# Six row buffers, a piece-wise weight stream and an earlier tile table in the expert stage of a gated cross-attention block

## The chip, the core and the metric

One NeuronCore of one Trainium2 chip. The metric is the device time of one execution in microseconds. PE is TensorE, DVE is VectorE, ACT is ScalarE, POOL is GpSimd, SP is SyncE.

## The reference, cut to what matters

```
x = x + tanh(g_xattn) * perceiver_attention(ctx_1024, layernorm(x), mask)
h = layernorm(x)                                   # 3584 rows of 256
bids = sigmoid(h @ conf_w.T + conf_b) * wealth     # 8 experts
top 2 of bids per row, weights = softmax of the two bids
ffn(e) = (silu(h @ gate_w[e].T) * (h @ up_w[e].T)) @ down_w[e].T    # 256 -> 1024 -> 256
x = x + tanh(g_ffn) * sum over the two chosen experts of weight * ffn(e)(h)
```

Inputs are float32. The routing of these inputs, worked out from the reference, is very uneven: sorted by size, the eight experts take 3583, 3288, 290, 3, 1, 1, 1 and 1 rows.

## The kernel before

The first stage (attention, 32 batches) ends with each row's normed copy scattered to a region of `routed_rows` in DRAM for each of its two experts. The second stage, which the change is about, walks over 63 tiles of 128 rows. The experts are sorted by size at run time; the n-th of them is called place n. With the counts above, place 0 has tiles 0 to 27, place 1 has 28 to 53, place 2 has 54 to 56, and places 3 to 7 have the tiles 57, 58, 59, 60 and 61; tile 62 is empty and counts as place 7.

**A tile.** POOL loads 128 rows into a buffer `xt` (line 553), PE transposes it (`tile_T`, line 1581), ACT and DVE split it into two float16 halves `xT` (high by ACT, line 848, low by DVE, line 1316). PE forms gate and up products in two halves of 512 columns (`gate_up`), ACT takes silu (line 854), DVE multiplies (`gated`, line 1326), the second half is transposed (`act_T`, line 1616), and both are split (`act_hi`, line 864, `act_lo`, line 1332). PE makes the down product `yP`, DVE weighs it into `ysb` (`weigh`, line 1339) and POOL adds its rows to `out` by an indirect DMA (`add_tile`, line 604). PE's order in step t, written out by hand, is: first half of gate and up for tile t, act_T of tile t-1, tile_T of tile t+1, second half of gate and up, down of tile t-1, then `weights_there` for the place of tile t+1. All five engines run the 64 steps unrolled, each in its own hand-written order, and meet at semaphores.

**POOL's order.** In step t, POOL waits until the add of tile t-2 has landed (`s_add`), loads tile t+2 into `xt[(t+2) % 4]`, which held tile t-2, and issues the add of tile t-1:

```
if holds(t, 2, NT):
    pool.wait_ge(s_add, t * 16 - 16)
if holds(t, AHEAD - 2, NT - 3):
    load_tile(t + 2, (k + 2) % 4)
...
add_tile(t - 1, (k - 1) % 4)
```

**Experts' weights.** An expert is 3 MB of float32. It is loaded into `raw` in six pieces of 512 KB, ACT sums its squares (`expert_squares`, line 802), a scale comes from them (PE, DVE, POOL), and ACT and DVE write a high and a low float16 half of each piece into `W2` (`expert_hi`, line 812; `expert_lo`, line 1181). One expert is done in every five steps (SPAN = 5), so that place p is split in steps 5(p-1) to 5(p-1)+4. `W2` has four slots and one spare slot. Places 0 to 3 go to the slots; places 4 to 7 are written in the spare slot, put to DRAM (`split_experts`, 3 MB, line 818, one DMA on ACT's queue), and loaded back by SP (`load_place`, line 404, four DMAs of 768 KB, all issued before the wait for them) into slot n % 4 once place n-4 has had its last tile:

```
sp.wait_ge(s_wput, ...)      # it was put to DRAM
sp.wait_ge(s_down, last + 1) # the slot's old place has had its last tile
load_place(n)                # and waits until all of it has landed
```

So place 5 can be loaded only after tile 53, place 6 after tile 56 and place 7 after tile 57, and SP loads them one after the other. PE waits in `weights_there` at the end of the step before the place's first tile.

**The tile table** (`tile_table`, 22 short instructions of DVE, lines 1114 and 1369 to 1388) gives each tile its place and its row. It stands behind DVE's step 0.

Of the kernel before, what the change touches and what calls it, by code (L numbers as in the profile page):

```python
# [5 lines left out]
F32 = mybir.dt.float32  # L6
# [4 lines left out]
ALU = mybir.AluOpType  # L11
# [3 lines left out]
P = 128  # L15
B, S, D = 32, 112, 256
# [11 lines left out]
E, I = 8, 1024  # L28
# [11 lines left out]
SLOTS = 4  # L40
# [7 lines left out]
NT = (2 * TOK + E * (P - 1)) // P  # L48
XROWS = E * CAP + P
XW = D + 2  # L50
WCOL = 3 * KD * I
WG, WU, WD = 0, KD * I, 2 * KD * I
PIECES = 6
PCOL = WCOL // PIECES
AHEAD = 4
assert AHEAD * P * E <= 2 * (TOK - 8 * S)
RELOADS = 4
TURNED = (1,)
X_TOP = 2.0 ** 10
A_TOP = 2.0 ** -21  # L60
SPAN = 5
assert all(SPAN * p < -(-2 * (TOK - 8 * S) * p // (E * P)) for p in range(1, E))

ORDER = (0, 1, 2, 3, 4, 5, 6, 7)
# [18 lines left out]
def build(nc, x, ctxt, mask, scal, lnw, wqkv, wout, confw, confbw, wffn, out):  # L83
# [4 lines left out]
    with ctx:  # L88
        def sem(name):
            return ctx.enter_context(nc.semaphore(name))  # L90

        def sb(name, shape, dt, stack=ctx):
            return stack.enter_context(nc.sbuf_tensor(name, shape, dt))
# [37 lines left out]

        first_f = sb("first_f", [1, AHEAD], F32)
        first_i = sb("first_i", [1, AHEAD], I32)
        xt = [sb(f"xt{i}", [P, XW], F32) for i in range(AHEAD)]
        x1 = [sb(f"x1_{i}", [S, D], F32) for i in range(2)]
        filled = sb("filled", [S, E], F32)
        first_pref = sb("first_pref", [S, E], F32)
# [150 lines left out]
        s_whi, s_wlo, s_wput, s_there = sem("s_whi"), sem("s_wlo"), sem("s_wput"), sem("s_there")  # L288

        s_order, s_padr, s_tab, s_tabch, s_padw = [sem(n) for n in ("s_order", "s_padr", "s_tab", "s_tabch", "s_padw")]  # L290
        s_xt = [sem(f"s_xt{i}") for i in range(4)]
        s_xtp, s_xthi, s_xtlo, s_gu, s_silu, s_act = [sem(n) for n in (
            "s_xtp", "s_xthi", "s_xtlo", "s_gu", "s_silu", "s_act")]
        s_at, s_athi, s_atlo, s_down, s_yw, s_add = [sem(n) for n in (
# [7 lines left out]
        def apart(eng):  # L302

            eng.sem_inc(s_carry, 1)

        def holds(b, lo, hi):

            return lo <= b <= hi if isinstance(b, int) else True
# [24 lines left out]
        def piece_cols(c):  # L333
            return slice(c * PCOL, (c + 1) * PCOL)
# [4 lines left out]
        def _(sp):  # L339
# [60 lines left out]
            def load_place(n):  # L400

                step_ = WCOL // RELOADS
                for c in range(RELOADS):
                    sp.dma_start(W2[:, n % SLOTS, :, c * step_:(c + 1) * step_],
                                 wsp[n - SLOTS, :, :, c * step_:(c + 1) * step_]).then_inc(s_there, 16)
                sp.wait_ge(s_there, 16 * RELOADS * (n + 1))

# [10 lines left out]
            for n in range(SLOTS, E):  # L418

                last = sp.value_load(tile_end_i[0:1, n - SLOTS:n - SLOTS + 1], min_val=0, max_val=NT)  # L420
                sp.wait_ge(s_wput, 16 * (n - SLOTS + 1))
                sp.wait_ge(s_down, last + 1)
                apart(sp)
                load_place(n)
# [4 lines left out]
        def _(pool):  # L429
# [77 lines left out]
                apart(pool)  # L507
                nc.gpsimd.tensor_tensor(epow[:, :], ebound[:, :], minus_half[:, 0:3], ALU.pow).then_inc(s_epow, 1)  # L508

            def load_raw(p, some):  # L510

                e = pool.value_load(order_i[0:1, p:p + 1], min_val=0, max_val=E - 1)
                for c in some:
                    pool.wait_ge(s_wlo, (p - 1) * PIECES + c + 1)
                    apart(pool)
                    pool.dma_start(raw[:, piece_cols(c)],
                                   wffn[bass.ds(e, 1), :, piece_cols(c)].rearrange("a p c -> (a p) c")).then_inc(s_rawp[c], 16)

            def scatter(n, half):

                pool.wait_ge(s_slots, n + 1)
# [78 lines left out]
            def add_tile(t, k):  # L600

                pool.wait_ge(s_yw, t + 1)
                apart(pool)
                pool.indirect_dma_start(out[:, :], bass.IndirectOffsetOnAxis(ap=xt[k][:, D:D + 1].bitcast(I32), axis=0),  # L604
                                        ysb[k % 2][:, :], None, compute_op=ALU.add).then_inc(s_add, 16)

            def step(t, k):

                if holds(t, 2, NT):
                    pool.wait_ge(s_add, t * 16 - 16)  # L610
                    apart(pool)
                if holds(t, AHEAD - 2, NT - 3):
                    load_tile(t + 2, (k + 2) % 4)
                p = t // SPAN + 1
                if p < E and t % SPAN == 3:
                    expert_pow(p)
                if holds(t, 1, NT):
                    add_tile(t - 1, (k - 1) % 4)
                if p < E - 1 and t % SPAN == 4:
                    load_raw(p + 1, range(0, 3))  # L620
                if 2 <= p < E and t % SPAN == 0:
                    load_raw(p, range(3, PIECES))

            pool.wait_ge(s_tab, 1)
            pool.wait_ge(s_scat[0], 64 * QUADS)
# [12 lines left out]
        def _(act):  # L638
# [165 lines left out]
            def expert_hi(p, c):  # L804

                if c == 0:
                    act.wait_ge(s_esc, p + 1)
                    if p == 0:
                        act.wait_ge(s_pv, H * (B - 1))
                    if p > SLOTS:  # L810
                        act.wait_ge(s_wput, 16 * (p - SLOTS))
                nc.scalar.activation(W2[:, in_place(p), 0, piece_cols(c)], raw[:, piece_cols(c)], ACT.Copy,
                                     scale=escale[:, c // 2:c // 2 + 1]).then_inc(s_whi, 1)

            def put_place(p):

                act.wait_ge(s_wlo, (p + 1) * PIECES)
                act.dma_start(wsp[p - SLOTS, :, :, :], W2[:, SLOTS, :, :]).then_inc(s_wput, 16)

            for part in range(2):  # L820
                norm_rows(0, 0, part)
# [44 lines left out]
            def step(t, k):  # L866
                q = k % 2
                if t < NT:
                    if t == 3:
                        act.wait_ge(s_tab, 1)  # L870
                    place = place_of(t)
                    silu(t, 0, place)
                if t > 0:
                    act_hi(t - 1, 1 - q, 1)
                if t < NT - 1:
                    tile_hi(t + 1, 1 - q)
                if t < NT:
                    if 0 not in TURNED:
                        act_hi(t, q, 0)
                    silu(t, 1, place)  # L880
                    if 0 in TURNED:
                        act_hi(t, q, 0)
                p, j = t // SPAN + 1, t % SPAN
                if p < E:
                    if j < 3:
                        for c in (2 * j, 2 * j + 1):
                            expert_squares(p, c)
                    else:
                        for c in range((j - 3) * 3, (j - 2) * 3):
                            expert_hi(p, c)  # L890
                if SLOTS < p <= E and j == 0:
                    put_place(p - 1)

            tile_hi(0, 0)
            for t in range(NT + 1):
# [3 lines left out]
        def _(dve):  # L899
# [435 lines left out]
            def weigh(t, k, place):  # L1335

                dve.wait_ge(s_down, t + 2)
                need(dve, s_add, (t - 1) * 16)
                nc.vector.tensor_scalar(ysb[k % 2][:, :], yP, xt[k][:, D + 1:D + 2], constant(place, 1), ALU.mult, ALU.mult).then_inc(s_yw, 1)  # L1339

            def step(t, k, place, last_place):
                q = k % 2
                p, j = t // SPAN + 1, t % SPAN
                if t < NT:
                    gated(t, 0, place)
                if t > 0:
                    act_lo(t - 1, 1 - q, 1)
                if t < NT - 1:
                    tile_lo(t + 1, 1 - q)
                if t < NT and 0 not in TURNED:  # L1350
                    act_lo(t, q, 0)
                if p < E and j == 3:
                    expert_bound(p, bP)
                if t < NT:
                    gated(t, 1, place)
                    if 0 in TURNED:
                        act_lo(t, q, 0)
                if p < E and j == 3:
                    expert_scale(p)
                if t > 0:  # L1360
                    weigh(t - 1, (k - 1) % 4, last_place)
                if p < E and j >= 3:
                    for c in range((j - 3) * 3, (j - 2) * 3):
                        expert_lo(p, c)

            def tile_table():
# [21 lines left out]
                nc.vector.tensor_scalar(t_row_i[:, :], t_row[:, :], float(E * CAP), None, ALU.min).then_inc(s_tab, 1)  # L1388

            tile_lo(0, 0)  # L1390
            place = None
            for t in range(NT + 1):
                last_place, place = place, None if t == NT else place_of(t)
                step(t, t % 4, place, last_place)
                if t == 0:
                    tile_table()

        @block.tensor
        def _(pe):
# [175 lines left out]

            def tile_T(t, k):

                pe.wait_ge(s_xt[k], t // 4 * 16 + 16 if isinstance(t, int) else (t - k) * 4 + 16)
                need(pe, s_xtlo, t)
                for i in range(KD):  # L1580
                    last = nc.tensor.transpose(xP[:, i, :], xt[k][:, i * P:(i + 1) * P], ident[:, :])  # L1581
                last.then_inc(s_xtp, 1)
# [52 lines left out]
            def step(t, k, byte, last_byte):  # L1635
# [4 lines left out]
                if t > 0:  # L1640
                    act_T(t - 1, 1)
                if t < NT - 1:
                    tile_T(t + 1, (k + 1) % 4)
                if t // SPAN + 1 < E and t % SPAN == 3:
                    expert_sums(t // SPAN + 1, bP)
                if t < NT:
# [58 lines left out]
```

## Time and profile before

| | |
|---|---|
| median of three runs | 1494.72 us (1493.54 to 1495.35) |
| the profiled execution's own time | 1497.75 us |
| its span | 1496.1 us |
| mean granted clock of TensorE | 0.975 |
| share of the span that PE, DVE, ACT, POOL are busy | 91%, 69%, 62%, 32% |

The span is 1.65 us shorter than the execution's own time and the median is 3.03 us below that. The expert stage runs from about 880 us to the end. In the rows below, L1406 is the line of the one helper that issues all products, so that groups are told apart by their tiles: `gP<-xT,W` x24 is the first product of a tile's step and marks the step's start, `yP<-W,aT` x24 is the down product.

### The profile page before, as it was taken

The numbers are of one execution on the slowest core, as the hardware profiler recorded it, in microseconds if no ns is written. First come the engines' busy times: TensorE is split into PE (matmuls) and PEld (weight loads), VectorE is DVE, ScalarE is ACT, GpSimd is POOL, SyncE is SP. The second block draws the span as 40 slices with busy tenths as digits, with TensorE's granted clock in tenths as the row PEclk, the third lists the DMA queues.
The fourth block names the chain that finished last, engine by engine and source line by source line (L and its number), as shares of the span: only waits on it lengthen the run. The fifth ranks groups of instructions, "written<-read, shape, count | busy, mean of one in ns | idle before, by whom it ended". The sixth has DMA issues, their size and how long they took to land. (4 is left out here: it accounts for less than half of the span.)

```text
span 1496.1 us, 41585 instructions
## 1 busy us (share of the span) xinstructions
PE 1367.3 (91%) x13880; PEld 973.6 (65%) x13880; DVE 1036.2 (69%) x2552; ACT 931.4 (62%) x1940; POOL 475.7 (32%) x644
## 2 busy tenths in 40 slices
PE   1999999999999999999999769999988899999986
PEld 1466666666666666666666547777766677778765
DVE  4688889898898998988987866555653553344332
ACT  4687878787878787878777845655554442332221
POOL 4323233324325234243341323333332321222221
PEclk9999999999999999999999869999999999999998
DMA  4010101111102011111112162344525832111461
GB/s 119 21 40 25 41 25 52 38 40 38 52 22 66 24 45 45 29 49 39 38 37 96 40 208 60 84 114 114 178 59 184 277 99 41 31 32 33 115 195 19
DMA packets 52178, 107.16 MB, mean 72 GB/s; under 512 B 10704, under 2 KB 32592, under 8 KB 51472
## 3 DMA queue, kind: packets, MB, share of 16 engines
q0 software_dynamic: 20448, 43.13, 11.7%
q1 hardware_dynamic: 29824, 46.70, 9.9%
q10 hardware_dynamic: 1712, 14.70, 2.7%
q8 instruction: 127, 2.08, 0.6%
q14 instruction: 67, 0.55, 0.1%
HBM read 69.16 MB, written 35.34 MB: 70 GB/s over the span
## 5 line engine op out<-in xcount | busy, mean ns | idle before, releaser
L854 ACT ACTIVATE sg<-gP,consts 128x512 f32<-128x512 f32 x126 | 86.2, 685 | 260.3 <-PE uP L1406 260.3
L1326 DVE SCALAR_TENSOR_TENSOR act_h<-uP,consts,sg 128x512 f32<-128x512 f32 x126 | 94.5, 750 | 219.6 <-ACT sg L854 219.5
L1406 PE MATMUL fP<-zTs,ws 128*128 128x112 f16 (+1 forms) x1536 | 220.2, 294 | 10.7 <-POOL zTs L485 8.9
L708 ACT ACTIVATE pr<-ms,nmax 112x488 f32<-112x488 f32 x256 | 179.0, 699 | 16.5 <-DVE nmax L962 14.9
L1406 PE MATMUL fP<-ws,zTs 128*128 128x512 f16 x768 | 187.0, 380 | 0.4 <-DVE kT L952 0.2
L962 DVE CUSTOM_DVE_ANT_0 ms<-simP,madd,sim_undo 112x488 f32<-112x488 f32 x256 | 184.2, 719 | 2.9 <-DVE placed L1131 0.6
L1406 PE MATMUL yP<-W,aT 128*128 (+1 forms) x1512 | 177.4, 275 | 8.1 <-DVE aT L1332 8.1
L1406 PEld LDWEIGHTS fP<-zTs,ws 128*128 128x128 f16 x1536 | 109.7, 99 | 101.6 <-issue 37.3
L1406 PEld LDWEIGHTS yP<-W,aT 128*128 128x128 f16 x1512 | 148.3, 99 | 42.2 <-issue 10.0
L968 DVE SCALAR_TENSOR_TENSOR pT<-ptP,pT 122x448 f16<-122x448 f32 x256 | 158.0, 617 | 21.0 <-ACT pT L715 20.1
L604 POOL DMA_INDIRECT out<-ysb,xt x63 | 105.3, 1672 | 203.5 <-DVE ysb L1339 189.6
L715 ACT ACTIVATE pT<-ptP 122x448 f16<-122x448 f32 x256 | 137.7, 538 | 39.2 <-PE ptP L1464 38.1
L1406 PE MATMUL oP<-v,pT 122*128 122x64 f16 x3072 | 133.2, 194 | 21.7 <-DVE pT L968 18.9
L1464 PE MATMUL ptP<-ident,pr 112*122 112x112 f32 x1024 | 141.6, 260 | 0.5 <-DVE filled L1073 0.5
L1406 PEld LDWEIGHTS oP<-v,pT 122*128 122x128 f16 x3072 | 122.2, 98 | 29.8 <-DVE pT L968 29.8
L1464 PEld LDWEIGHTS ptP<-ident,pr 112*122 112x122 f32 x1024 | 114.3, 139 | 25.2 <-issue 1.2
L485 POOL TENSOR_TENSOR zTs<-zT,zTs 128x1200 f16<-128x1200 f32 x32 | 79.2, 2474 | 157.3 <-ACT zTs L689 157.2
L1406 PEld LDWEIGHTS fP<-ws,zTs 128*128 128x128 f16 x768 | 68.0, 98 | 82.0 <-issue 14.4
L1454 PE MATMUL simP<-kT,qT 64*128 64x488 f16 x768 | 101.5, 368 | 11.8 <-DVE nmax L962 8.5
L553 POOL DMA_DIRECT2D xt<-routed_rows x63 | 35.7, 567 | 232.3 <-issue 211.1
L952 DVE SCALAR_TENSOR_TENSOR v<-fP,v 122x512 f16<-122x512 f32 x128 | 88.3, 690 | 27.0 <-ACT v L701 25.8
L952 DVE SCALAR_TENSOR_TENSOR kT<-fP,kT 128x488 f16<-128x488 f32 x128 | 84.8, 663 | 31.7 <-ACT kT L701 31.5
(218 smaller groups left out, 2549.4 us busy)
## 6 DMA issues: line engine op xcount, KB each, us to landing
raw<-wffn POOLq DMA_DIRECT2D x36, 512.0 KB, 6.7
split_experts<-W ACTq DMA_DIRECT2D x4, 3072.0 KB, 10.6
W<-split_experts SPq DMA_DIRECT2D x16, 768.0 KB, 8.4
xc<-ctxt SPq DMA_DIRECT2D x32, 375.0 KB
xt<-routed_rows POOLq DMA_DIRECT2D x63, 129.0 KB, 2.4
raw<-wffn SPq DMA_DIRECT2D x12, 512.0 KB, 7.7
xl<-x SPq DMA_DIRECT2D x32, 112.0 KB
xres<-x SPq DMA_DIRECT2D x32, 112.0 KB, 4.6
```

The source lines that it names most:

```text
L485: nc.gpsimd.tensor_tensor(zTs[p][:, 1, :, :], zT[:, :, :], zTs[p][:, 0, :, :], ALU.subtract).then_inc(s_zsplit, 1)
L604: pool.indirect_dma_start(out[:, :], bass.IndirectOffsetOnAxis(ap=xt[k][:, D:D + 1].bitcast(I32), axis=0), ysb[k % 2][:, :], None, compute ...
L708: nc.scalar.activation(pr[h % 2][:, :], ms[h % 2][:, :], ACT.Exp, bias=nmax[p][:, h:h + 1], scale=-1.0, accum_out=rsum[p][:, h:h + 1]).the ...
L715: nc.scalar.activation(pT[h % 2][:, 0, :, 0:S], ptP[h % 2][0:KR, :, 0:S], ACT.Copy, scale=P_TOP).then_inc(s_pthi, 1)
L854: nc.scalar.activation(sg[i][:, :], gP[i][:, :], ACT.Silu, scale=constant(place, 0)).then_inc(s_silu, 1)
L952: nc.vector.scalar_tensor_tensor(out=o, in0=i, scalar=1.0 / TOP, in1=hi, op0=ALU.mult, op1=ALU.subtract).then_inc(s_plo, 1)
L962: nc.vector.tensor_tensor_reduce(out=ms[h % 2][:, :], in0=simP[h % 2][0:S, 0:NK], in1=madd[p][:, :], scale=sim_undo[0:S, 0:1], scalar=3.0e ...
L968: nc.vector.scalar_tensor_tensor(out=pT[h % 2][:, 1, :, 0:S], in0=ptP[h % 2][0:KR, :, 0:S], scalar=P_TOP, in1=pT[h % 2][:, 0, :, 0:S], op0 ...
L1326: nc.vector.scalar_tensor_tensor(out=act_h[i][:, :], in0=uP[i][:, :], scalar=constant(place, 2), in1=sg[i][:, :], op0=ALU.mult, op1=ALU.mu ...
L1406: last = nc.tensor.matmul(o, lhs(k, a), rhs(k, c), start=n == 0, stop=n == len(todo) - 1)
L1454: last = nc.tensor.matmul(simP[i][:, 0:NK], qT[p][r, a, h // 2, :], kT[p][r, c, h // 2, :], start=t == 0, stop=t == len(PARTS) - 1)
L1464: last = nc.tensor.transpose(ptP[h % 2][0:KR, c, 0:S], pr[h % 2][:, c * KR:(c + 1) * KR], ident[0:S, 0:S])
```

## The change

- Rows have six buffers `xt` instead of four. POOL loads tiles 4 and 5 in its step 0, and tile t+4 in step t.
- The loads of `raw` for places 2 to 7 move from POOL's queue to ACT's queue, one piece at a time, and the put of a place becomes six puts of one piece (512 KB each). ACT issues them behind its work of the steps 4, 0 and 1 of a span, two pieces in each, each piece after a wait for its low half.
- ACT's sums of squares move from two pieces in each of the steps 0, 1, 2 to three in each of the steps 1 and 2.
- DVE's low halves move from three in step 3 and three in step 4 to 2, 3 and 1 in the steps 3, 4 and 0; one of those of step 4, and that of step 0, stand ahead of `weigh`.
- SP reloads a place in eight pieces of 384 KB instead of four of 768 KB, and waits before each piece until the one before has landed.
- The tile table moves from behind DVE's step 0 to ahead of it.

```diff
-RELOADS = 4
+XT_BUFS = 6
+RELOADS = 8
+SQUARES_AT = {1: (0, 1, 2), 2: (3, 4, 5)}
+HI_AT = {3: (0, 1, 2), 4: (3, 4, 5)}
+LO_EARLY = {4: (2,), 0: (5,)}
+LO_LATE = {3: (0, 1), 4: (3, 4)}
+FREE_AT = {4: (0, 1), 0: (2, 3), 1: (4, 5)}
...
                 for c in range(RELOADS):
+                    sp.wait_ge(s_there, 16 * (RELOADS * n + c))
                     sp.dma_start(W2[:, n % SLOTS, :, c * step_:(c + 1) * step_],
                                  wsp[n - SLOTS, :, :, c * step_:(c + 1) * step_]).then_inc(s_there, 16)
...
-                sp.wait_ge(s_wput, 16 * (n - SLOTS + 1))
+                sp.wait_ge(s_wput, 16 * PIECES * (n - SLOTS + 1))
...
-                if holds(t, AHEAD - 2, NT - 3):
-                    load_tile(t + 2, (k + 2) % 4)
+                if t == 0:
+                    for n in range(AHEAD, XT_BUFS):
+                        load_tile(n, n)
+                if 2 <= t < NT - 4:
+                    load_tile(t + 4, (t + 4) % XT_BUFS)
...
-                if p < E - 1 and t % SPAN == 4:
-                    load_raw(p + 1, range(0, 3))
-                if 2 <= p < E and t % SPAN == 0:
-                    load_raw(p, range(3, PIECES))
...
-                act.wait_ge(s_wlo, (p + 1) * PIECES)
-                act.dma_start(wsp[p - SLOTS, :, :, :], W2[:, SLOTS, :, :]).then_inc(s_wput, 16)
+            def put_piece(p, c):
+                act.wait_ge(s_wlo, p * PIECES + c + 1)
+                act.dma_start(wsp[p - SLOTS, :, :, piece_cols(c)], W2[:, SLOTS, :, piece_cols(c)]).then_inc(s_wput, 16)
+            def next_raw(p, c):
+                e = act.value_load(order_i[0:1, p:p + 1], min_val=0, max_val=E - 1)
+                act.wait_ge(s_wlo, (p - 1) * PIECES + c + 1)
+                act.dma_start(raw[:, piece_cols(c)],
+                              wffn[bass.ds(e, 1), :, piece_cols(c)].rearrange("a p c -> (a p) c")).then_inc(s_rawp[c], 16)
...
+                done = p if j == SPAN - 1 else p - 1
+                if j in FREE_AT and 1 <= done < E:
+                    for c in FREE_AT[j]:
+                        if done + 1 < E:
+                            next_raw(done + 1, c)
+                        if done >= SLOTS:
+                            put_piece(done, c)
...
             tile_lo(0, 0)
+            tile_table()
...
-                if t == 0:
-                    tile_table()
```

## Rows read from the trace of the kernel before

**Rows 1.** The page, part 1: busy time and share by engine.

```profile
PE 1367.3 (91%) x13880; PEld 973.6 (65%) x13880; DVE 1036.2 (69%) x2552; ACT 931.4 (62%) x1940; POOL 475.7 (32%) x644
```

**Rows 2.** Waits of PE, 875 to 1496 us: total us, times, longest.

```profile
PE xP L1581 <- DMA xt<-routed_rows: 24.3, 10, 5.1
PE yP L1406 <- DVE aT L1332: 8.1, 9, 2.9
```

**Rows 3.** Timeline, steps 0 and 1: start us, us, engine, line, op, tiles, [idle before].

```profile
878.91 0.42 DVE L1316 SCALAR_TENSOR_TENSOR xT<-xP,xT 128x256 f16<-128x256 f32 x1
...
884.62 0.75 DVE L1326 SCALAR_TENSOR_TENSOR act_h<-uP,consts,sg 128x512 f32<-128x512 f32 x1 [5.30 <-ACT sg L854]
...
886.52 1.50 PE L1406 MATMUL gP<-xT,W 128*128 128x128 f16 x24
...
888.11 0.14 DVE L1114 TENSOR_TENSOR counts<-filled,reg_off 1x8 f32<-1x8 f32 x1
...
894.00 0.18 DVE L1388 TENSOR_SCALAR t_row_i<-t_row 1x64 int32<-1x64 f32 x1
...
895.49 4.46 PE L1406 MATMUL yP<-W,aT 128*128 128x256 f16 x24 [2.88 <-DVE aT L1332]
...
899.74 1.55 PE L1406 MATMUL gP<-xT,W 128*128 128x128 f16 x24
```

**Rows 4.** Timeline, step 22, in which PE waits longest for rows.

```profile
1072.56 1.64 POOL L604 DMA_INDIRECT out<-ysb,xt  x1 [3.52 <-DVE ysb L1339]
...
1079.55 1.50 PE L1406 MATMUL gP<-xT,W 128*128 128x128 f16 x24
...
1084.40 1.06 ACT L802 ACTIVATE junk<-raw 128x1024 bf16<-128x1024 f32 x1 [5.55 <-DMA raw<-wffn]
...
1084.70 0.55 POOL L553 DMA_DIRECT2D xt<-routed_rows  x1 [8.85 <-issue]
...
1088.36 0.69 PE L1581 MATMUL xP<-ident,xt 128*128 128x128 f32 x2 [5.11 <-DMA xt<-routed_rows]
...
1096.79 1.50 PE L1406 MATMUL gP<-xT,W 128*128 128x128 f16 x24
```

**Rows 5.** A stretch of step 22: busy us (instructions) by engine, granted clock, DMA share, GB/s.

```profile
1088.40:1094.00 5.60, 5.60 (x15) 2.23 (x16) 1.12 (x2) 0.90 (x2) 0.57 (x1) 0.50 0.15 34
```

**Rows 6.** Timeline, first and last start of 16 steps, 38 to 54.

```profile
1252.20 1.50 PE L1406 MATMUL gP<-xT,W 128*128 128x128 f16 x24
...
1391.69 1.50 PE L1406 MATMUL gP<-xT,W 128*128 128x128 f16 x24
```

**Rows 7.** Timeline, starts of the steps 55 and 61.

```profile
1400.83 1.50 PE L1406 MATMUL gP<-xT,W 128*128 128x128 f16 x24
...
1462.52 1.50 PE L1406 MATMUL gP<-xT,W 128*128 128x128 f16 x24
```

**Rows 8.** Timeline of SP's queue: the reloads of places 5 and 7.

```profile
1401.09 0.52 SPq L404 DMA_DIRECT2D W<-split_experts  x1
...
1402.96 0.76 SPq L404 DMA_DIRECT2D W<-split_experts  x1
...
1444.03 2.69 SPq L404 DMA_DIRECT2D W<-split_experts  x4
```

**Rows 9.** DMA issues of short windows: KB, us from issue to landing.

```profile
W<-split_experts SPq DMA_DIRECT2D x1, 768.0 KB, 4.9
...
W<-split_experts SPq DMA_DIRECT2D x1, 768.0 KB, 10.6
...
raw<-wffn SPq DMA_DIRECT2D x1, 512.0 KB, 4.0
...
xt<-routed_rows POOLq DMA_DIRECT2D x1, 129.0 KB, 2.4
```

**Rows 10.** DVE's low halves, and ACT's put: ns min/median/max.

```profile
L1181 DVE SCALAR_TENSOR_TENSOR W<-raw,escale,W x48: 1274/1278/1286, 855.8 to 1222.9; 128x1024 f16<-128x1024 f32 x48
...
L818 ACTq DMA_DIRECT2D split_experts<-W x4: 331/335/346, 1072.4 to 1226.6; - x4
```

More of the change, by code:

```diff
@@ L133, in build @@
         first_i = sb("first_i", [1, AHEAD], I32)
-        xt = [sb(f"xt{i}", [P, XW], F32) for i in range(AHEAD)]
+        xt = [sb(f"xt{i}", [P, XW], F32) for i in range(XT_BUFS)]
         x1 = [sb(f"x1_{i}", [S, D], F32) for i in range(2)]
@@ L290, in build @@
         s_order, s_padr, s_tab, s_tabch, s_padw = [sem(n) for n in ("s_order", "s_padr", "s_tab", "s_tabch", "s_padw")]
-        s_xt = [sem(f"s_xt{i}") for i in range(4)]
+        s_xt = [sem(f"s_xt{i}") for i in range(XT_BUFS)]
         s_xtp, s_xthi, s_xtlo, s_gu, s_silu, s_act = [sem(n) for n in (
@@ L508, in expert_pow @@
                 nc.gpsimd.tensor_tensor(epow[:, :], ebound[:, :], minus_half[:, 0:3], ALU.pow).then_inc(s_epow, 1)
[L510 to L517, printed above, removed]
             def scatter(n, half):
@@ L604, in add_tile @@
                 pool.indirect_dma_start(out[:, :], bass.IndirectOffsetOnAxis(ap=xt[k][:, D:D + 1].bitcast(I32), axis=0),
-                                        ysb[k % 2][:, :], None, compute_op=ALU.add).then_inc(s_add, 16)
+                                        ysb[t % 2][:, :], None, compute_op=ALU.add).then_inc(s_add, 16)
             def step(t, k):
@@ L617, in step @@
                 if holds(t, 1, NT):
-                    add_tile(t - 1, (k - 1) % 4)
-                if p < E - 1 and t % SPAN == 4:
-                    load_raw(p + 1, range(0, 3))
-                if 2 <= p < E and t % SPAN == 0:
-                    load_raw(p, range(3, PIECES))
+                    add_tile(t - 1, (t - 1) % XT_BUFS)
             pool.wait_ge(s_tab, 1)
@@ L810, in expert_hi @@
                     if p > SLOTS:
-                        act.wait_ge(s_wput, 16 * (p - SLOTS))
+                        act.wait_ge(s_wput, 16 * PIECES * (p - SLOTS))
                 nc.scalar.activation(W2[:, in_place(p), 0, piece_cols(c)], raw[:, piece_cols(c)], ACT.Copy,
                                      scale=escale[:, c // 2:c // 2 + 1]).then_inc(s_whi, 1)
-            def put_place(p):
-                act.wait_ge(s_wlo, (p + 1) * PIECES)
-                act.dma_start(wsp[p - SLOTS, :, :, :], W2[:, SLOTS, :, :]).then_inc(s_wput, 16)
+            def put_piece(p, c):
[6 more added lines that the diff above has]
+                              wffn[bass.ds(e, 1), :, piece_cols(c)].rearrange("a p c -> (a p) c")).then_inc(s_rawp[c], 16)
             for part in range(2):
@@ L883, in step @@
                 p, j = t // SPAN + 1, t % SPAN
[L884 to L892, printed above, removed]
+                if p < E and j in SQUARES_AT:
+                    for c in SQUARES_AT[j]:
+                        expert_squares(p, c)
+                if p < E and j in HI_AT:
+                    for c in HI_AT[j]:
+                        expert_hi(p, c)
+                done = p if j == SPAN - 1 else p - 1
[5 more added lines that the diff above has]
+                            put_piece(done, c)
             tile_hi(0, 0)
@@ L1338, in weigh @@
                 need(dve, s_add, (t - 1) * 16)
-                nc.vector.tensor_scalar(ysb[k % 2][:, :], yP, xt[k][:, D + 1:D + 2], constant(place, 1), ALU.mult, ALU.mult).then_inc(s_yw, 1)
+                nc.vector.tensor_scalar(ysb[t % 2][:, :], yP, xt[t % XT_BUFS][:, D + 1:D + 2], constant(place, 1), ALU.mult, ALU.mult).then_inc(s_yw, 1)
             def step(t, k, place, last_place):
@@ L1359, in step @@
                     expert_scale(p)
+                done = p - 1 if j == 0 else p
+                if 1 <= done < E and j in LO_EARLY:
+                    for c in LO_EARLY[j]:
+                        expert_lo(done, c)
                 if t > 0:
                     weigh(t - 1, (k - 1) % 4, last_place)
-                if p < E and j >= 3:
-                    for c in range((j - 3) * 3, (j - 2) * 3):
+                if p < E and j in LO_LATE:
+                    for c in LO_LATE[j]:
                         expert_lo(p, c)
@@ L1576, in tile_T @@
             def tile_T(t, k):
-                pe.wait_ge(s_xt[k], t // 4 * 16 + 16 if isinstance(t, int) else (t - k) * 4 + 16)
+                pe.wait_ge(s_xt[k], t // XT_BUFS * 16 + 16)
                 need(pe, s_xtlo, t)
@@ L1642, in step @@
                 if t < NT - 1:
-                    tile_T(t + 1, (k + 1) % 4)
+                    tile_T(t + 1, (t + 1) % XT_BUFS)
                 if t // SPAN + 1 < E and t % SPAN == 3:
```

## The prediction

> **What bounds the kernel now.** I read the page's first part, then the waits of PE over the expert stage, then the timeline step by step. PE is busy for 91% of the span and no other engine for over 69% [rows 1], so what PE does not wait for costs little. An undisturbed step takes (1391.69 - 1252.20) / 16 = 8.72 us [rows 6]. From step 1 at 886.52 to step 55 at 1400.83 there are 54 steps in 514.3 us [rows 3, 7]; at 8.72 they would take 470.9, so 43.4 us are lost there. From 1400.83 to step 61 at 1462.52 six steps take 61.7 us where 52.3 would do [rows 7]: 9.4 more. From there to the end of the span, 1496.1, it is 33.6 us. PE's idle time has two main names [rows 2]: it waits for a tile's rows ten times, 24.3 us, and for DVE's low halves nine times, 8.1 us.
>
> **How a wait for rows arises.** In step 22 the add issued at 1072.56 lands so late that POOL issues the next load of rows only at 1084.70, 12.1 us later; PE sits idle for 5.11 us, and the step takes 1096.79 - 1079.55 = 17.24 us [rows 4]. That is 8.72 + 5.11 + 3.4: the last part is the clock, since PE's granted clock was 0.50, its lower level (1.2 of 2.4 GHz), for some 5.6 us after the idle time [rows 5]. The same pattern stands behind the other nine waits, seven of them before 1400.83.
>
> **Six buffers, raw and puts off POOL's queue.** The load of tile t+4 is now issued in step t rather than that of t+2, after the same wait. That is two steps, 17.4 us, more lead. The longest wait was 5.11 us [rows 4], so all ten should go, with their clock. The add may then take two steps before DVE waits for `ysb`, and 12.1 us is less than 17.4.
>
> **Tile table.** It runs from 888.11 to 894.18, 6.07 us of DVE, and PE waits 2.88 us for the low half behind it; then the down product takes 4.46 us [rows 3]. The step takes 899.74 - 886.52 = 13.22 us, 4.5 over 8.72. Moved to 879.33, behind the first `xT`, it ends at 885.40. DVE had idled until 884.62 there, so `gated` is 0.78 us late, the next `xT` is ready at about 886.6, and PE wanted it at 886.52. The 4.5 us are gained and 0.1 lost.
>
> **Split steps.** From 899.74 to 1079.55, 20 steps took 8.99 us each [rows 3, 4], 0.27 over 8.72; a part of that are short waits for DVE, which had three low halves of 1.28 us in one step [rows 10] and has two now. Of 34 such steps' 9.2 us I let about half, 4.5, stay. So of the 43.4 us, 38.9 go and step 55 begins at 1361.9. ACT gains no work but up to twelve DMA issues per place, 0.34 us each by its put [rows 10], twice that where the piece needs more descriptors: some 2.6 us behind 3.7 us of squares (three of 1.06 [rows 4] and their readout). It has some 5 us free in a step, and raw 4 and 5, issued at the end of step 1, have about 5 us before their squares. I count nothing for it; if that cover fails, see the fourth rival.
>
> **The reload.** This is the part with a loss. Before, four DMAs of 768 KB were in flight together: issued from 1401.09, the last at 1402.96 landed 10.6 us later, 12.5 us for 3 MB [rows 8, 9]. Now there is only one of 384 KB in flight, and its whole latency is paid eight times. No row shows 384 KB alone. Bounds: 129 KB take 2.4 us, 768 KB take 4.9 [rows 9]. Between them by size: 2.4 + (384 - 129) / (768 - 129) x 2.5 = 3.4; from 129 and 512 KB (4.0) it is 3.5. I take 3.5 and 0.1 from landing to the next issue: 3.6 us a piece, 28.8 a place. The ends are 2.4 and 4.9; the nearest, 512 KB with others behind it, is 4.0.
>
> What that costs hangs on the routing. Place 5 can be loaded only after tile 53, that is from 1361.9 = T on, place 6 after 56, place 7 after 57, while PE wants them at the ends of the steps 58, 59 and 60: T + 34.9, T + 43.6 and T + 52.3. Place 5 is there at T + 28.8, in time. Place 6 follows it on SP and is there at about T + 58: PE stands still for 14 us. Place 7 is there at T + 24 x 3.6 + 1.0 (two waits and register loads between places, 0.5 each) = T + 87.4: PE stands still for another 20 us. Before, the same three reloads were through in time or nearly (the last began at 1444.03, [rows 8]), and step 61 began at T + 61.7. Place 4's reload has some 30 steps and costs nothing however slow.
>
> The Trainium skill's page "DMA: Bandwidth & Descriptors", section "Anatomy of one DMA", puts a single DMA at about 2.0 us plus its bytes over 436 GB/s, of which most of the 2.0 us is the wait for the write's receipt. By its figure, fitted for GpSimd's queue, a piece is 2.9 us, an estimate, and the sum below would be 24 x 0.6 = 14 us less.
>
> **Sum.** T 1361.9 + 86.4 + 1.0 + 3.4 (clock after the stall, as in step 22) + 33.6 = 1486.3 for a span of 1496.1: 9.8 less, of which 38.9 are gained ahead of tile 54 and 29.1 given back behind it. The execution's own time of 1497.75 would be 1487.9, and the median of the runs, 1494.72, becomes 1484.9.
>
> **Rivals.**
> 1. A reload piece costs 4.2 us (as 512 KB, and a little for the wait, or more because its runs are shorter): 24 x 0.6 = 14.4 more, 1499.3, slower. For it: the 4.0 of rows 9; against: it is the larger piece with others behind it. It decides from 3.6 + 9.8 / 24 = 4.0 us on.
> 2. A piece costs near the small end, 3.0: 24 x 0.6 less, 1470.5. For it: 129 KB take 2.4 [rows 9]. The page above speaks for this one.
> 3. The reload isn't late at all (the eight pieces are in flight together after all, or the places are needed later): T + 52.3 + 33.6 = 1447.8, a median of 1446.4. Against: the wait is for the piece before, written out.
> 4. The gain ahead of tile 54 is half lost, since ACT comes late to silu behind its DMA issues and waits for pieces: 21 steps (three of each of seven places) by 1 us, about 1505. For it: ACT did wait 5.55 us for a piece in step 22 [rows 4]; against: two steps rather than one now lie between most pieces' load and use.
>
> **How the numbers follow.** My forecast, pieces of 3.3 to 3.95 us and a gain of 35 to 42 ahead, 0.54: its own range is 1476 to 1494. Rival 1 0.20, rival 2 0.11, rival 3 0.03, rival 4 0.12. The range for 8 in 10 reaches from 1469 (rival 2) to 1502 (rival 1). A change of under 0.2%, 3 us, can hardly be told from none. Faster: the forecast without its upper edge (0.50), rivals 2 and 3 (0.14): 0.64. Within 0.2%: the edges of the forecast and of rival 1, 0.11. Slower: 0.25.
>
> **What the profile of the changed kernel would show.** PE's waits for `xt` gone; step 1 of 8.7 us; step 55 near 1362; SP's issues of the reload one every 3.6 us, 24 of them without a gap from step 55 on; in steps 59 and 60 PE idle for some 14 and 20 us with nothing but the reload's landing behind it; then a few us at the lower clock. The forecast is wrong if the spacing of SP's issues is beyond 3.3 to 4.0 us, or if step 55 begins later than 1368.

## The result, and the profile after

| | before | changed |
|---|---|---|
| median (lowest to highest, runs) | 1494.61 us (1491.73 to 1495.51, 8) | 1502.53 us (1498.02 to 1504.66, 8) |
| span of the profiled execution | 1496.1 us | 1500.9 us |
| start of step 55 | 1400.83 | 1373.51 |
| from there to the start of step 61 | 61.7 us | 94.5 us |
| from there to the end | 33.6 us | 32.9 us |

The changed kernel is slower: ratio 1.0053, 95% interval 1.0039 to 1.0066. 1485 us had been forecast, with a range up to 1502.0; the median lies above both. The profile shows a gain and a loss that nearly cancel, in the two places that were foretold: the gain was smaller than forecast and the loss larger.

The waits of PE over the expert stage of the changed kernel (total us, times, longest), beside [rows 2]:

```profile
PE gP L1417 <- DMA W<-split_experts: 40.2, 2, 21.1
PE yP L1417 <- DVE aT L1340: 9.3, 5, 2.3
```

All ten waits for rows are gone. In their place stand two waits for reloaded weights, 40.2 us. The timeline of PE at the steps that answer to [rows 3] (1 and 2), [rows 4] (22 and 23) and [rows 7] (55, 60 and 61):

```profile
887.66 1.50 PE L1417 MATMUL gP<-xT,W 128*128 128x128 f16 x24
896.21 1.50 PE L1417 MATMUL gP<-xT,W 128*128 128x128 f16 x24
...
1072.91 1.50 PE L1417 MATMUL gP<-xT,W 128*128 128x128 f16 x24
1081.44 4.45 PE L1417 MATMUL yP<-W,aT 128*128 x24 [2.26 <-DVE aT L1340]
...
1373.51 1.50 PE L1417 MATMUL gP<-xT,W 128*128 128x128 f16 x24
...
1435.95 2.74 PE L1417 MATMUL gP<-xT,W 128*128 128x128 f16 x24 [19.09 <-DMA W<-split_experts]
...
1468.01 2.74 PE L1417 MATMUL gP<-xT,W 128*128 128x128 f16 x24 [21.09 <-DMA W<-split_experts]
```

Step 1 takes 8.55 us instead of 13.22. Step 22 takes 12.81 us, from 1072.91 to 1085.72, instead of 17.24: the 5.11 us of waiting for rows are gone, but 2.26 us of waiting for DVE's low half are new, and the down product behind them takes 4.45 us instead of the 2.78 of other steps, at a mean granted clock of 0.60 from 1081.44 to 1085.70. From step 1 to step 55 it is 485.9 us instead of 514.3. Then come the two long waits. The start of the chain that ended last, from step 55 on, says what they wait for (start us, us, what):

```profile
1373.78 3.49 DMA W<-split_experts
1377.29 3.78 DMA W<-split_experts
1381.08 4.07 DMA W<-split_experts
1385.16 5.37 DMA W<-split_experts
...
1394.13 4.50 DMA W<-split_experts
...
1402.37 3.89 DMA W<-split_experts
1406.28 0.27 SPq L427
...
1406.98 3.44 DMA W<-split_experts
...
1443.53 5.66 DMA W<-split_experts
...
1449.20 4.14 DMA W<-split_experts
...
1464.35 3.49 DMA W<-split_experts
```

Twenty-four pieces follow each other from 1373.78 to 1467.84. Within a place nothing but 0.02 us lies between them; between two places the register load and waits take 0.7 us (1406.26 to 1406.98). Nineteen pieces take 3.4 to 3.9 us, 3.6 in the mean, and the other five 4.07, 4.14, 4.50, 5.37 and 5.66. Over all 24 it is (1468.01 - 1373.51) / 24 = 3.94 us each, the two gaps included.

Where ACT comes late in step 22, its own timeline shows (ACTq is its queue's issuing):

```profile
1073.55 1.06 ACT L799 ACTIVATE junk<-raw 128x1024 bf16<-128x1024 f32 x1
1074.28 0.35 ACTq L821 DMA_DIRECT2D raw<-wffn  x1
...
1074.68 0.91 ACTq L815 DMA_DIRECT2D split_experts<-W  x1
1076.31 0.34 ACTq L821 DMA_DIRECT2D raw<-wffn  x1
1076.69 0.82 ACTq L815 DMA_DIRECT2D split_experts<-W  x1
1079.12 0.69 ACT L858 ACTIVATE sg<-gP,consts 128x512 f32<-128x512 f32 x1 [4.42 <-issue]
```

The last square ends at 1074.61 and silu begins at 1079.12, though its product was ready near 1075.8. The four issues take 2.42 us, 0.33 of them while the square still runs. Between them and after them ACT's queue shows gaps: 0.72 us ahead of the third issue, where the kernel loads a register, and 1.61 us from the end of the last issue (1077.51) to silu, which the trace doesn't explain.

### The profile page after: what moved, and what is told of

It is laid out like the page before. It is cut to its first block and busy times, and to the rows that moved or that the text cites. A ratio compares the mean times of both kernels' runs of the same rounds, so it can differ in the third digit from the quotient of the medians.

```text
span 1500.9 us, 41659 instructions
## 1 busy us (share of the span) xinstructions
PE 1358.6 (91%) x13880; PEld 975.0 (65%) x13880; DVE 1035.3 (69%) x2552; ACT 932.7 (62%) x1940; POOL 455.1 (30%) x608
## 5 line engine op out<-in xcount | busy, mean ns | idle before, releaser
L1417 PE MATMUL oP<-v,pT 122*128 122x64 f16 x3072 | 133.5, 194 | 20.4 <-DVE pT L976 17.6
L1417 PEld LDWEIGHTS oP<-v,pT 122*128 122x128 f16 x3072 | 122.5, 98 | 28.8 <-DVE pT L976 28.8
L1417 PE MATMUL gP<-xT,W 128*128 128x128 f16 x1512 | 99.2, 224 | 41.8 <-DMA W<-split_experts 40.2
L1417 PEld LDWEIGHTS gP<-xT,W 128*128 (+1 forms) x1512 | 93.5, 100 | 44.8 <-issue 42.7
```

The costliest lines, as they stand in the source:

```text
L1417: last = nc.tensor.matmul(o, lhs(k, a), rhs(k, c), start=n == 0, stop=n == len(todo) - 1)
```

## The experiments

Each run's median stands beside runs of the kernel before on the same chip. The experiments 1 to 4 share one chip, 5 to 8 a second and 9 and 10 a third, on which the kernel before took 1494.2, 1492.75 and 1491.7 us; between these groups a difference of 2 or 3 us says little. "Open" means that no reload piece waits for the one before it.

**1. Four open pieces.** The reload as it was before; all else as changed.

```diff
-RELOADS = 8
+RELOADS = 4
...
-                    sp.wait_ge(s_there, 16 * (RELOADS * n + c))
```

> The changed kernel with the reload of the kernel before: four pieces of 768 KB, no wait between them. Theory (the serial reload makes the whole loss at the end): no wait of PE for W; step 61 begins at step 55 + 52.3 us, not + 94.5, step 55 stays near 1373.5, and the span is about 1373.5 + 52.3 + 33 = 1459, some 42 us below the changed kernel's 1500.9 (ratio to the kernel before 0.976). Rival (3 MB in flight at once delays the adds and rows, as it did before): one or two waits of PE for xt of 2 us and the clock behind them, 1465 or more.

Measured: 1459.42 us, ratio 0.9769 (0.9741 to 0.9798), span 1457.1. No wait of PE for W, none for xt. Starts of the steps 55 and 61:

```profile
1372.62 1.50 PE L1416 MATMUL gP<-xT,W 128*128 128x128 f16 x24
...
1424.94 2.03 PE L1416 MATMUL gP<-xT,W 128*128 128x128 f16 x24
```

52.3 us, as expected. The reload's manner alone costs 1500.9 - 1457.1 = 43.8 us of span, and the rest of the change together is worth some 35 us (1494.2 - 1459.42).

**2. Eight open pieces.** Only the line with the wait is taken out.

> The changed kernel with eight pieces of 384 KB, but all eight in flight: the number of pieces is kept, only the wait between them goes. Theory (the wait costs, not the size of the pieces): as with four open pieces, span about 1459, a place landing some 12.5 us after its first issue. Rival (small pieces are slow by themselves, 3.8 us each whatever is in flight): the span stays near 1500.

Measured: 1461.78 us, ratio 0.9792 (0.9761 to 0.9823), span 1459.5. The number of pieces costs at most a little: PE waits once for W, 3.4 us before step 61, and step 61 begins 55.6 us after step 55. The places 6 and 7 took 13.4 and 15.0 us from first issue to landing, somewhat more than the 12.5 expected. It is the wait between pieces that costs.

**3. Four pieces with the wait.** RELOADS = 4, the wait kept.

> The changed kernel with four pieces of 768 KB and the wait for the piece before. Theory (each piece pays a fixed latency of some 2.6 us beside 1.2 us for 384 KB): 5.0 to 5.2 us a piece, place 7 there at step 55 + 12 x 5.1 + 1 = 62 us, span near 1373.5 + 62 + 33.5 = 1469. Rival (the time goes by bytes alone): 9 MB take the same 91 us and the span stays near 1500.

Measured: 1474.07 us, ratio 0.9863 (0.9833 to 0.9893), span 1472.9. The four pieces of place 6 and the first of place 7 in the chain that ended last, and the start of step 61:

```profile
1400.30 4.98 DMA W<-split_experts
1405.30 4.87 DMA W<-split_experts
1410.18 4.63 DMA W<-split_experts
1414.83 4.63 DMA W<-split_experts
1420.17 5.20 DMA W<-split_experts
```

```profile
1439.69 2.74 PE L1417 MATMUL gP<-xT,W 128*128 128x128 f16 x24 [9.56 <-DMA W<-split_experts]
```

A piece of 768 KB takes 4.8 us in the mean of the eight in the chain, one of 384 KB 3.86 (the chain above without its two gaps, 94.06 - 1.4, over 24): doubling the bytes adds 0.9 us, so some 2.9 us of each piece don't depend on its size. With the nineteen shorter pieces alone, 3.6 us, it is 1.2 and 2.4 us. So this part is an estimate from two sizes, 2.4 to 2.9 us. The rival, time by bytes, would have left the span at 1500. Step 61 began 65.6 us after step 55, not 62: I had left out that place 5 is through before place 6's slot is free at 1400.3, so only eight of the twelve pieces stand on the path.

**4. The serial reload alone**, put into the kernel before.

```diff
-RELOADS = 4
+RELOADS = 8
...
                 for c in range(RELOADS):
+                    sp.wait_ge(s_there, 16 * (RELOADS * n + c))
```

> The kernel before with only one part of the change: eight pieces of 384 KB, each after a wait for the one before. Theory (this part alone costs at the end, whatever is ahead): step 55 stays near 1400.8, step 61 begins 94 us later instead of 61.7, span near 1400.8 + 94 + 33 = 1528, ratio 1.021. Rival (smaller pieces leave room for the adds and take away the waits for xt near the end, which pays for them): within 1% of the kernel before.

Measured: 1531.0 us, ratio 1.0245 (1.0212 to 1.0277), span 1530.0. Step 55 at 1402.52, step 61 at 1494.67, 92.2 us later. The three serial reloads take about as long whatever is ahead of them (94.5 us in the changed kernel). What they cost differs: 92.2 - 61.7 = 30.5 us here, 94.5 - 52.3 = 42.2 us in the changed kernel, since the kernel before had already lost 9.4 us to waits for rows in these steps. As the rival says, those waits are gone here (five are left, 20.0 us, all ahead of step 55), but they pay for only a part.

**5. Six buffers alone**, in the kernel before.

```diff
+XT_BUFS = 6
...
-                if holds(t, AHEAD - 2, NT - 3):
-                    load_tile(t + 2, (k + 2) % 4)
+                if t == 0:
+                    for n in range(AHEAD, XT_BUFS):
+                        load_tile(n, n)
+                if 2 <= t < NT - 4:
+                    load_tile(t + 4, (t + 4) % XT_BUFS)
```

> The kernel before with only the six row buffers and the load of tile t+4 in step t; raw loads stay on POOL's queue, a place is put in one DMA, the reload is the old one. Theory (the late rows were the loss, and their lead cures it alone): no wait of PE for xt is left; 24.3 us of waits and 10 to 14 us of slow clock behind them go, the time is 1494 - 36 = 1458. Rival (the adds and ACT's waits of up to 5.6 us for raw pieces stand behind the same transfers and come up next, as waits of PE for DVE's low halves): half of it stays, 1475 or so.

Measured: 1470.59 us, ratio 0.9856 (0.9837 to 0.9876), span 1466.1. The waits of PE and ACT over its expert stage:

```profile
ACT junk L806 <- DMA raw<-wffn: 29.8, 12, 7.4
...
PE yP L1410 <- DVE aT L1336: 13.2, 10, 2.9
```

The waits for rows are gone, and the lead alone does that. But the rival is nearer in size: ACT still waits for raw pieces, 29.8 us with 7.4 at the longest (23.9 and 5.5 in the kernel before), and PE waits 13.2 us for DVE's low halves instead of 8.1 [rows 2]. The gain is 22 us, not 36. That the waits removed had covered a part of these is the likely reading; no run shows it by itself.

**6. The tile table alone**, in the kernel before: `tile_table()` ahead of step 0.

> The kernel before with only the tile table ahead of step 0. Theory: step 1 takes 8.6 us instead of 13.2 (11.6 in another run), the time is 3 to 4.6 us less, 1490. Rival (step 0 gets later by as much, since DVE is 6 us late for the first silu): no difference.

Measured: 1488.47 us, ratio 0.998 (0.9964 to 0.9997). Step 1:

```profile
886.45 1.50 PE L1405 MATMUL gP<-xT,W 128*128 128x128 f16 x24
894.99 1.50 PE L1405 MATMUL gP<-xT,W 128*128 128x128 f16 x24
```

8.54 us, and step 0 isn't later. The interval is wide, but the profile shows the mechanism as expected. The size depends on the clock: step 1 took 13.22 us in the profile of before and 11.61 in that of experiment 4, with the same order of DVE's work and the same wait of 2.88 us. The down product behind it took 4.46 and 2.79 us, at a mean granted clock of 0.66 and 1.00 from 895 to 900 us.

**7. Puts on SP.** As 1, and the 24 puts are taken off ACT; SP issues them in one loop ahead of its reloads.

```diff
-                        if done >= SLOTS:
-                            put_piece(done, c)
...
+            for p in range(SLOTS, E):
+                for c in range(PIECES):
+                    sp.wait_ge(s_wlo, p * PIECES + c + 1)
+                    sp.dma_start(wsp[p - SLOTS, :, :, piece_cols(c)], W2[:, SLOTS, :, piece_cols(c)]).then_inc(s_wput, 16)
```

> The changed kernel with the open reload of four pieces, whose 24 put pieces are issued by SP ahead of its reloads instead of by ACT. Compared with the open reload of four pieces (1459.4). Theory (ACT comes late to silu behind two raw issues and two puts with 0.5 to 1.6 us each, in the steps 22, 27 and 32): these steps take 9 us or less instead of 10.4 to 11.0, the time is 5 to 7 us less, 1453. Rival (three squares in one step and the two raw issues are enough to make ACT late): within 2 us of 1459.4.

Measured: 1451.29 us, ratio 0.9716 (0.9698 to 0.9734). The steps 22, 27 and 32 took 10.66, 10.96 and 10.41 us in experiment 1 and are under 9.0 here. ACT's issues were what made it late in these steps. Step 34 still takes 10.19 us.

**8. Raw loads and puts on SP.** As 7, and SP issues each raw load ahead of the put of the same piece; ACT issues nothing in this stage.

> As the one with the puts on SP, and the raw loads of places 2 to 7 are issued by SP too, so that ACT issues no DMA in this stage. Theory: what is left of ACT's lateness goes too; 1452, at most 2 us under the one with the puts alone. Rival (a piece on SP waits in order behind the others and comes later to the squares): ACT waits for raw pieces and the time is above that one's.

Measured: 1446.43 us, ratio 0.9694 (0.9674 to 0.9713), span 1444.6. Steps 55 and 61:

```profile
1359.69 1.50 PE L1420 MATMUL gP<-xT,W 128*128 128x128 f16 x24
...
1412.31 2.01 PE L1420 MATMUL gP<-xT,W 128*128 128x128 f16 x24 [0.48 <-DMA W<-split_experts]
```

It gains more than I expected, 4.9 us against experiment 7 where at most 2 were expected, and 13 against experiment 1, because the steps 8, 13, 18, 23, 28 and 33, which took 9.3 to 9.6 us each, are under 9.0 too, and so is step 34. This version beats both kernels, by 3.1% of the former's median beside it, and by 3.7% of the latter's, which is from other runs.

**9. Raw loads on SP, puts on ACT.** As 1, with the raw loads alone moved.

> The changed kernel with the open reload of four pieces; the raw loads of places 2 to 7 go to SP, the puts stay on ACT. Compared with the open reload (1459.4), the one with the puts on SP (1451.3) and the one with both on SP (1446.4). Theory (ACT's late silu of steps 22, 27 and 32 comes from its four DMA issues together; the steps 8, 13, 18, 23, 28 and 33 of 9.3 to 9.6 us come from the raw loads of pieces 4 and 5 being issued late by ACT): both kinds of steps get to 9.0 or less, the time is about 1448. Rival (the puts alone, with 0.5 to 1.6 us each, make ACT late, and the steps of 9.6 us have nothing to do with the raw loads): the waits of the steps 22, 27 and 32 stay, 1456 or more.

Measured: 1451.81 us, ratio 0.9732 (0.9701 to 0.9764), span 1449.3. The steps 22, 27 and 32 are under 9.0: two puts on ACT are borne, four DMA issues are not, so no one kind is to blame. Of the six slow steps 8, 13, 18 and 33 are under 9.0, while 23 and 28 still take 9.35 and 9.36, and step 34 takes 11.37, with a wait of 2.65 us for DVE. Expected were 1448; the theory holds for the waits, and for the slow steps only in part.

**10. One register load for two raw issues.** As 1; `act.value_load` is taken out of `next_raw` and stands once ahead of each pair.

> The changed kernel with the open reload of four pieces, in which ACT loads the register with the expert's number once for two pieces rather than once a piece; its DMA issues stay. Compared with the open reload (1459.4). Theory (ACT's lateness in the steps 22, 27 and 32 is some 4.8 us of issuing, of which the register loads between the issues are 0.4 to 0.7 each): one load of two gone takes 0.5 us of 1.5 to 2 off each wait, the time is 1 to 3 us less. Rival (the issues themselves take all of it): no difference.

Measured: 1456.21 us, ratio 0.9757 (0.9725 to 0.9789). The interval overlaps that of experiment 1, and its three waits (2.54, 1.80 and 1.93 us) aren't shorter than those of experiment 1 (1.72, 1.98 and 1.54). The steps 8, 13 and 18 do get shorter, 9.06 us, 9.02 and under 9.0. In step 22 the gap ahead of the third issue falls from 0.72 us to 0.18, but the gap ahead of silu grows from 0.97 to 1.96 us, and silu begins 4.84 us after the last square rather than 4.02. Whether the register load matters to ACT's lateness in other steps is not settled by this.

Two pieces in flight at a time, a way between the serial and the open reload, wasn't tried.

## Why the prediction was wrong, point by point

The sum was 1486.3 for the span and 1500.9 was measured, 14.6 us more. The median is off by 17.6: the other 3.0 us are there because the profiled execution of the kernel before lay 3.0 us above its median, which I took off, and that of the changed kernel lay at its median. The terms of the sum:

| term | forecast | measured | difference |
|---|---|---|---|
| start of step 55 | 1361.9 | 1373.5 | +11.6 |
| three reloads | 87.4 | 94.5 | +7.1 |
| step 61 to the end, slow clock in it | 37.0 | 32.9 | -4.1 |

- **Six buffers.** Right that the lead of two steps removes every wait for rows: none is left in the changed kernel or in experiment 5.
- **Tile table.** Right: 8.55 us for step 1. It began at 887.66 rather than at 886.6; 0.8 us of that is that step 0 began at 880.23 rather than at 879.47.
- **The step that failed first: "I count nothing for it"**, of ACT's DMA issues. I had put the issues of a step at 2.6 us and ACT's free time in a step at 5. The issues alone took 2.42 us in step 22, but with the gaps around them it was 4.5 us from the last square to silu. The steps 22, 27 and 32 lost 8.3 us over 8.72 each. Experiments 7, 8 and 9 take issues off ACT and each removes the waits of these three steps. This is the fourth rival's mechanism, at 8 us rather than 20. I weighed an average of free time; what counts is that the issues stand right ahead of silu and that silu stands right ahead of the low half for which PE waits.
- **Step 34** lost 1.7 us by another way. ACT issues nothing ahead of its silu there; the scale of place 7 comes late. POOL computes it (`epow`) behind its wait for an add and its load of rows, in the changed kernel only 0.96 us after step 34 has begun. ACT's three high halves wait for it, and silu stands behind them. It falls into step 34 in the experiments 1, 7, 9 and 10 too, and each of them loses 1.3 to 2.7 us there; in experiment 8 it starts in step 33, and nothing is lost. I had no term for it. In the changed kernel:

```profile
1188.57 0.92 POOL L515 TENSOR_TENSOR epow<-ebound,minus_half 128x3 f32<-128x3 f32 x1
...
1189.93 3.23 ACT L809 ACTIVATE W<-raw,escale 128x1024 f16<-128x1024 f32 x3 [4.05 <-DVE escale L1178]
```

- **The steps 8, 13, 18, 23, 28 and 33.** In the changed kernel the steps 13, 18, 28 and 33 lost 0.8 to 0.9 us each and step 8 0.6, 4.0 us in all, with no wait named: the products themselves are stretched (1.73 and 2.04 us in step 13 instead of 1.50). With the raw loads on SP they are mostly gone (experiment 8; in experiment 9 two stay), but the cause stays open. With all this, the term of 4.5 us that I had left for the split steps was 15.0.
- **The second step that failed: a reload piece at 3.6 us.** With the gaps I had 3.64; it was 3.94. The reading by interpolation between 129 and 768 KB was right for nineteen of the pieces (3.6 in the mean); what it missed are the five longer ones, 5.7 us over that together. What made these long isn't shown. A difference of 0.30 us, paid 24 times, is 7.1 us. The decision point of the first rival, 4.0, was nearly reached, and with the lost 11.6 us ahead the sign turned. The first and the fourth rival both came true in part, and I had priced them one at a time.
- **That the reload is late at all, where, and for whom**, was right: 19.1 us ahead of step 60 and 21.1 ahead of step 61, instead of 14 and 20. Experiments 1 and 2 remove it; experiment 4 shows it alone.
- **The rule of the Trainium skill** ("DMA: Bandwidth & Descriptors", "Anatomy of one DMA": about 2.0 us and the bytes over 436 GB/s) would give 2.9 us for a piece, an estimate by a fit for GpSimd's queue. The shortest here is 3.4, on SP's queue, and experiment 3 gives 2.4 to 2.9 us for the part that doesn't grow with size. The measurement decides: here the fixed part is larger. That it is the larger part of a piece of 384 KB agrees.
- **The clock.** It fell as expected: after each long idle time the first product takes 2.74 us instead of 1.50. Only step 61 stands on the path, which took 10.17 us instead of 8.55 in the kernel before, so this cost 1.6 us, not 3.4. The end after it was shorter for another reason: the last add was issued 7.7 us before the end of the span rather than 10.0. Why is not shown, and that this took 2.3 us off the miss is luck.

## What to carry to other kernels

A wait between DMAs that are only a few hundred KB long pays their whole latency each time, here 3.6 us or more for 384 KB; count how many such pieces stand in one row on a queue, and when the last of them is wanted, not only how much time the transfers have on average. Here the uneven routing left one tile per place at the end, and three reloads that fit into 52 us when each has its pieces in flight together (experiment 1) took 94 us one piece at a time. A DMA issue on a compute engine is an instruction in its order: look at what stands right behind it, not at the engine's busy share. And where two rivals are independent, price them together.

## What the runs showed of the hardware

- A DMA of 384 KB on SP's queue took 3.4 to 3.9 us from one issue to the next when each waits for the landing of the one before, in nineteen of 24 cases, and 4.1 to 5.7 in the others; one of 768 KB took 4.6 to 5.2. Four of 768 KB in flight together take 12.5 us [rows 8, 9], eight of 384 KB one at a time 28.8 to 32.5.
- A put of 512 KB from two halves in SBUF took ACT's queue between 0.52 and 1.63 us to issue, where the put of 3 MB in long runs took 0.34 [rows 10]:

```profile
L815 ACTq DMA_DIRECT2D split_experts<-W x24: 520/727/1632, 1053.8 to 1214.2; - x24
```

- In the 19 us in which PE stood still ahead of step 60 the mean granted clock was 0.59 of full speed, so that the lower of the two levels, 1.2 GHz, held for most of it, and after it the first products ran at the lower level, 2.74 us instead of 1.50, with a mean granted clock of 0.53 from 1435.95 to 1441 (the columns as in [rows 5]):

```profile
1416.90:1435.90 19.00, 0.00 (x0) 0.00 (x0) 0.54 (x1) 0.00 (x0) 1.56 (x1) 0.59 0.44 119
```
